# Graph network layer: eight-step rounds whose one half made by a one-hot product goes from 384 to all 512 columns, in seven parts

**Trace summary.** One profiled execution on the slowest core, in us unless ns is written; L12 is line 12 of the kernel. 1 busy time (PEld: TensorE's weight loads), 2 busy tenths in 40 slices (PEclk: granted clock), 3 DMA queues, 4 the chain that ended last, 5 costly groups with the idle time before them and its releaser, 6 DMA issues.

```text
span 979.5 us, 22842 instructions
## 1 busy us (share of the span) xinstructions
PE 926.9 (95%) x6158; PEld 795.4 (81%) x6158; DVE 762.4 (78%) x1863; ACT 604.0 (62%) x1080; POOL 715.2 (73%) x748
## 2 busy tenths in 40 slices
PE   5899999999999999999989999899989999999994
PEld 5578888888888888888878888788878787887883
DVE  5797887787797788878777778678777778778784
ACT  2576566666666656665655655566655666756744
POOL 6777777777777777777777777777777777777722
PEclk8999999999999999999999999999999999999995
DMA  9844344344444434444443444444443433434402
GB/s 213 231 120 111 106 120 122 102 118 117 119 111 120 120 95 120 123 114 107 119 116 94 122 119 112 103 111 111 117 116 93 121 104 107 123 93 119 120 23 67
DMA packets 67153, 112.60 MB, mean 115 GB/s; under 512 B 19657, under 2 KB 43482, under 8 KB 67134
## 3 DMA queue, kind: packets, MB, share of 16 engines
q1 hardware_dynamic: 37934, 59.02, 21.4%
q0 software_dynamic: 23424, 48.02, 19.7%
q10 hardware_dynamic: 5776, 5.34, 2.5%
HBM read 106.51 MB, written 5.79 MB: 115 GB/s over the span
## 4 chain that ended last, share of the span: by engine, by line
PE 48%; POOL 26%; issue 12%; DVE 6%; DMA 3%; ACT 2%; DVEq 1%; POOLq 0%; SPq 0%; ACTq 0%
POOL rows L543 26%; PE bank L715 13%; PE bank L703 9%; PE bank L725 8%; PE bank L739 8%; PE bank L698 4%; DVE src_hot L1264 3%; DMA rows<-p_rows,index 2%; DMA xn<-in_x_dram 1%; PE bank L770 1%; DVEq L1205 1%; ACT th L972 1%; ACT feat L915 1%; PE bank L791 1%; PE bank L781 1%
## 5 line engine op out<-in xcount | busy, mean ns | idle before, releaser
L543 POOL DMA_INDIRECT rows<-p_rows,index x716 | 692.6, 967 | 220.4 <-issue 205.7
L962 ACT ACTIVATE th<-bank 128x512 f32<-128x512 f32 x202 | 120.5, 596 | 326.5 <-PE bank L703 326.4
L725 PEld LDWEIGHTS bank<-w2half,h 128*128 128x128 f32 x1612 | 209.4, 193 | 102.7 <-issue 101.3
L1284 DVE SCALAR_TENSOR_TENSOR h<-th,bank 128x512 f32<-128x512 f32 x202 | 138.1, 684 | 145.5 <-ACT th L962 142.6
L715 PE MATMUL bank<-src_hot,p_high 128*128 128x384 f32 x625 | 221.3, 354 | 6.8 <-DVE src_hot L1264 6.7
L1264 DVE TENSOR_SCALAR src_hot<-src_b,node 128x384 fp32r<-128x384 f32 x625 | 224.8, 424 | 0.0
L725 PE MATMUL bank<-w2half,h 128*128 128x128 f32 x1612 | 217.2, 278 | 0.4 <-ACT bank L978 0.4
L715 PE MATMUL bank<-src_hot,p_low 128*128 128x384 f32 x625 | 210.9, 337 | 0.0
L739 PE MATMUL bank<-hot,h 128*128 128x64 f32 x1612 | 209.4, 273 | 0.5 <-DVE z L1221 0.5
L703 PE MATMUL bank<-feat,left 128*128 128x512 f32 x404 | 209.2, 600 | 0.0
L739 PEld LDWEIGHTS bank<-hot,h 128*128 128x128 f32 x1612 | 198.0, 193 | 0.7 <-issue 0.7
(11 more groups left out here) (155 smaller groups left out, 496.6 us busy)
## 6 DMA issues: line engine op xcount, KB each, us to landing
near<-rel_rows SPq DMA_DIRECT2D x101, 256.0 KB
near<-in_edge_weight_dram SPq DMA_DIRECT2D x100, 200.0 KB
rows<-p_rows,index POOLq DMA_INDIRECT x716
src_b<-src_rows ACTq DMA_DIRECT2D x25, 192.0 KB, 3.7
left<-q_rows SPq DMA_DIRECT2D x101, 32.0 KB
p_rows<-p_out SPq DMA_DIRECT2D x6, 256.0 KB, 3.5
q_rows<-q_out SPq DMA_DIRECT2D x6, 256.0 KB
out_dram<-p_out SPq DMA_DIRECT2D x5, 256.0 KB, 2.6
```

The lines of the kernel that those rows point to most:

```text
L543: nc.gpsimd.indirect_dma_start(rows[:, s, j, :], None, table, bass.IndirectOffsetOnAxis(ap=index[:, s, j:j + 1], axis=0)).then_inc(gathere ...
L725: mm = nc.tensor.matmul(l2_ps[k][:, j * D:(j + 1) * D], h1[:, k, j * TILE:(j + 1) * TILE], w2half[:, :], start=False, stop=True, skip_grou ...
L1284: nc.vector.scalar_tensor_tensor(out=h1[:, k % 2, 0:size], in0=th1[:, k % 2, 0:size], scalar=1.0, in1=pre_bank(h, k)[:, 0:size], op0=ALU.a ...
```

**Starting point.**

| | before |
|---|---|
| time, median of 3 (us) | 979.36 (979.02 to 980.78) |
| profiled execution (us): its own time, its span | 981.39, 979.5 |
| granted clock of TensorE, mean | 0.979 |
| PE, busy us and share | 926.9, 95% |
| PEld (weight loads, beside PE) | 795.4, 81% |
| DVE (VectorE) | 762.4, 78% |
| ACT (ScalarE) | 604.0, 62% |
| POOL (GpSimd), without the pauses between gathers | 715.2, 73% |
| chain that ended last | PE 48%, POOL 26%, issue 12%, DVE 6% |

**Task.**

```
radial = exp(coeff * (distances[:, None] - offsets) ** 2)            # 50 columns
edge_features = concat([x[row], x[col], radial])
h = silu(edge_features @ Wm1 + bm1)
h = silu(h @ Wm2 + bm2)
messages = h @ Wm3 + bm3
out = segment_sum(messages, col, num_segments=3125)                  # col is sorted, row is not
u = silu(concat([x, out]) @ Wu1 + bu1) @ Wu2 + bu2
u = silu(u @ Wi1 + bi1) @ Wi2 + bi2
result = layernorm(x + u)
```

**Modification.** All four tiles of the one half in eight are now made by the one-hot product: its columns go from 384 to 512, and that half has no gather and no transpose left. The 25 blocks are worked in seven parts of three or four blocks (3, 4, 3, 4, 3, 4, 4) instead of five parts of five. VectorE makes a part in each of steps 1 to 7, TensorE sums it one step later, in steps 2 to 7 and step 0. The source numbers are loaded at step 0 instead of step 1, 256 KB instead of 192. VectorE's part is placed at the end of its step, and `update_c` stands later in TensorE's step.

```diff
--- before.py
+++ after.py
@@ -54,8 +54,8 @@
 GT = GROUP // TILE
 SLOTS = 8
 HOT_HALF = 1
-HOT_PARTS = 5
-HOT_TILES = 3
+HOT_PARTS = 7
+HOT_TILES = 4
 FAR = 8191
 
 
@@ -178,7 +178,8 @@
         hot_count = sb("hot_count", [P, 2, WIN])
         node_i = sb("node_i", [P, NB], I32)
         node = sb("node", [P, NB])
-        PART = NB // HOT_PARTS
+        PART = -(-NB // HOT_PARTS)
+        part_blocks = [range(NB * p // HOT_PARTS, NB * (p + 1) // HOT_PARTS) for p in range(HOT_PARTS)]
         HOT_COLS = HOT_TILES * TILE
         src_b = sb("src_b", [P, HOT_COLS])
         src_hot = sb("src_hot", [P, 2, PART, HOT_COLS], F32R)
@@ -710,11 +711,10 @@
                 if not loops(r):
                     pe.wait_ge(low_done, part + 1)
                 pe.wait_ge(src_hot_ready, r * HOT_PARTS + part + 1)
-                for b in range(PART):
+                for n, b in enumerate(part_blocks[part]):
                     for table in (p_high, p_low):
-                        mm = nc.tensor.matmul(bank[7][:, 0:HOT_COLS], table[:, part * PART + b, :],
-                                              src_hot[:, part % 2, b, :], start=part == 0 and b == 0 and table is p_high,
-                                              stop=True, skip_group_check=True)
+                        mm = nc.tensor.matmul(bank[7][:, 0:HOT_COLS], table[:, b, :], src_hot[:, part % 2, n, :],
+                                              start=b == 0 and table is p_high, stop=True, skip_group_check=True)
                 mm.then_inc(hot_summed, 1)
 
             def second_tiles(k, tiles, filled=False):
@@ -796,8 +796,6 @@
 
                 if loops(h) or h < H:
                     first_layer(h, g2, g4, k)
-                if n is not None and k == 5:
-                    update_c(early_run, n)
                 if loops(h) or 1 <= h <= H:
                     second_layer(h - 1, (k - 1) % SLOTS)
                 if k % 2 == 0 and later(h, 4):
@@ -806,8 +804,10 @@
                     sum_over_dst(h - 2, g - 1, (k - 2) % SLOTS)
                 if n is not None and k == 2:
                     update_b(early_run, n)
-                if k >= SLOTS - HOT_PARTS + 1 and (loops(h) or h < SLOTS):
-                    sum_hot(g4, k - (SLOTS - HOT_PARTS + 1))
+                if n is not None and k == 5:
+                    update_c(early_run, n)
+                if k >= 2 and (loops(h) or h < SLOTS):
+                    sum_hot(g4, k - 2)
                 if k == 0 and (loops(h) or h == H - 2):
                     sum_hot(g4 - 1, HOT_PARTS - 1)
 
@@ -978,7 +978,7 @@
                     nc.scalar.activation(l2_ps[k % 2][:, :].rearrange("p (t d) -> p t d", d=D),
                                          b2_all[:, :].rearrange("p (a d) -> p a d", a=1).broadcast_to([P, HT, D]),
                                          ACT.Copy).then_inc(b2_filled, 1)
-                if k == HOT_HALF and (loops(h) or h < SLOTS):
+                if k == 0 and (loops(h) or h < SLOTS):
 
                     if loops(h):
                         act.wait_ge(src_hot_ready, r * HOT_PARTS)
@@ -986,7 +986,7 @@
                                                         HALF * (HOT_HALF % 2) + HOT_COLS].broadcast_to([P, HOT_COLS]))\
                         .then_inc(src_b_loaded, 16)
                 if not loops(h) and h < HOT_PARTS:
-                    bs = slice(h * PART, h * PART + PART)
+                    bs = slice(part_blocks[h].start, part_blocks[h].stop)
                     if h == 0:
                         act.wait_ge(p_done, NCH)
                     nc.scalar.activation(p_high[:, bs, :], p_out[:, bs, :], ACT.Copy).then_inc(high_done, 1)
@@ -1016,7 +1016,7 @@
             act.wait_ge(base_done, 1)
             with act.If(is_fast(act) > 0):
                 for h in range(8):
-                    if h == HOT_HALF:
+                    if h == 0:
                         act.wait_ge(src_stored, 16)
                     step(h, 0, (h + 2) // 4, h)
                 with act.Fori(0, LOOPS - EARLY) as i:
@@ -1260,15 +1260,14 @@
                     dve.wait_ge(hot_summed, r * HOT_PARTS)
                 if part >= 2:
                     dve.wait_ge(hot_summed, r * HOT_PARTS + part - 1)
-                for b in range(PART):
-                    m = nc.vector.tensor_scalar(src_hot[:, part % 2, b, :], src_b[:, :],
-                                                node[:, part * PART + b:part * PART + b + 1], None, ALU.is_equal)
+                for n, b in enumerate(part_blocks[part]):
+                    m = nc.vector.tensor_scalar(src_hot[:, part % 2, n, :], src_b[:, :], node[:, b:b + 1], None, ALU.is_equal)
                 m.then_inc(src_hot_ready, 1)
 
             def split_p(part):
 
                 dve.wait_ge(high_done, part + 1)
-                bs = slice(part * PART, part * PART + PART)
+                bs = slice(part_blocks[part].start, part_blocks[part].stop)
                 nc.vector.tensor_tensor(p_low[:, bs, :], p_out[:, bs, :], p_high[:, bs, :], ALU.subtract).then_inc(low_done, 1)
 
             def step(h, r, g, k, n=None):
@@ -1310,8 +1309,6 @@
                     take_sums(g - 1, 1 - s, b)
                 if not loops(h) and 1 <= h <= HOT_PARTS:
                     split_p(h - 1)
-                if k >= SLOTS - HOT_PARTS and (loops(h) or h < SLOTS):
-                    hot_src(h, r, k - (SLOTS - HOT_PARTS))
                 if n is not None and k == 1:
                     first_silu(early_run, n)
                 if n is not None and k == 4:
@@ -1320,6 +1317,8 @@
                     add_x(early_run, n)
                 if n is not None and k == 7:
                     sum_squares(early_run, n)
+                if k >= 1 and (loops(h) or h < SLOTS):
+                    hot_src(h, r, k - 1)
 
             take_turned()
             center_wi2()
```

**Predicted.** With 24 gathers off GpSimd, rows cease to be the limit and the already full TensorE bounds the kernel: 960 + 60 (products) + 4 (series starts) - 3 (transposes) + 2 (VectorE, source numbers) = 1023 us, range 1009 to 1039.

**After the run.** Run time went up by 2.9%.

The kernel after took 1008.07 us (1006.98 to 1008.94, 4 runs) against 980.07 us (979.02 to 981.12, 4 runs), a ratio of 1.0286 (95% interval 1.0270 to 1.0302): 28 us slower. The profiled execution has a span of 1006.3 us, at a mean granted clock of 0.987 (before: 979.5 us, 0.979).

A forecast was written before the change was run, and what follows sets the result against it.

The forecast's parts named there:

- TensorE alone would stand at 960 us: Whole kernel before, paced by TensorE only: 979.4 us less 13.4 us of row waits and 6 us of slow clock.
- the waits for rows, 13.4 us: Later part of the loop: TensorE runs out of rows gathered ahead and waits 13.4 us in all.
- estimate of slow clock: After waits for rows, TensorE works at the lower clock for a while: four places at 1.6 us each.
- the products: One-hot products at 512 columns take 40 to 55 ns more each; 50 to 69 us, 60 in the sum.
- 34.8 us a round as TensorE's own pace: First half of the loop: TensorE, where nothing holds it up, starts step 1 of a round every 34.8 us.
- products paced by their weight loads: 384-column products limited by weight loads, smaller parts filling pauses: about 970 us; faster had a chance of 0.03.
- seven parts and VectorE's load as pure cost: Seven parts instead of five, with more VectorE work, only add time: +4 us and +2 us in the sum.
- +4 us for two more starts of a series: Two more parts a round on TensorE, each with a slower first product, add about 4 us.
- +2 us for VectorE's load and the later arrival of the source numbers: VectorE some 90% busy, source numbers with one step to land instead of two: 1 to 3 us together.
- 60 - 3: Widening on TensorE: 60 us for wider one-hot products, less 3 us (2.6 estimated) for 24 transposes saved.

**Why the prediction was wrong.**

**The main cause of the outcome.** The kernel became slower because 50 products a round got 512 instead of 384 columns, on TensorE, which was full (95% busy): 55 ns more for each of 1,250 products, 69 us. The widening alone, in five parts and the old order, took 1037.2 us, 57 us more than before (980.2). That is already a balance: leaving out of the kernel before the 24 gathers that the change saves, with nothing widened and the transposes kept, gave 963.2 us, so the gathers are worth 17 us and the widening costs 74. Working the products in seven parts (one at the end of nearly every step) brought it to 1015.9, and the new order (VectorE's compares behind its update work, TensorE's last update product at the end of its step) to 1008.1. The direction was forecast; the size was not: 1023 us with 1009 to 1039 as the range, and 1008.1 came.

**Right: TensorE alone would stand at 960 us.** The prediction took the waits for rows, 13.4 us, and an estimated 6 us of slow clock off the time before. Measured: 963.2 us. (The estimate of slow clock had four places at 1.6 us; the rounds that stand out are three, of 39.4 to 39.8 us.) The step from two nearly equal engines to one limit was read well: the profile page's share of GpSimd in the chain (26%) says that it matters, and the idle time before the transposes (13.7 us) says how much it can give. The granted clock was 0.97 in the stretches of the kernel before that held long waits (500 to 550, 600 to 650, 700 to 750 us) and 1.00 from 50 to 950 us in the kernel after; the mean went from 0.979 to 0.987.

**At the edge of the forecast: the products.** 40 to 55 ns more each were forecast, 60 us were put in the sum. The timelines have 0.175 and 0.232 us a product, so 55 ns or a little more, and 1,250 of them cost 69 us or a little more: the term was some 9 us too small. The section "Step-by-step: what each phase is for" of the Trainium skill's page "TensorE: Matmul & The Clock Gate" puts the gap between streamed matmuls at one cycle for each moving column, and about 2.5 ns on top in its worked case of 512 columns. An estimate from its one cycle a column at 2.4 GHz is 0.160 us for 384 columns and 0.213 us for 512, or 0.42 ns a column. The traces come near that slope (0.43 ns a column) and lie 15 to 18 ns above the estimate at either width, so the measurement decides the price.

**Wrong: 34.8 us a round as TensorE's own pace.** This is the step that failed. The prediction took the rounds of the first half, 34.8 us each, for rounds in which nothing holds TensorE up, and built the new time on them. 34.8 us was the pace where rows did not hold TensorE up, but VectorE did. In these rounds TensorE went through three light steps without one-hot products (about 3 us each), came to step 4, and found VectorE still at the five compares of the first part: in one such round they ended at 168.46 us and the first product started at 168.51, 0.46 us late. With 512 columns in the same five parts the wait grew to 0.78 us and step 4 took 6.57 us against 5.62 of its like. The profile page nearly hides this: it shows 6.8 us of idle time before the products of the high part and 9.6 us before their weight loads (7.5 of it for VectorE), small beside TensorE's 926.9 us busy, and the rows read for the prediction did not include it. With a first part of a single block and five parts still, the undisturbed round fell from 37.80 to 37.1 us, near the 36.98 of seven parts. (That kernel still took 1040.0 us, as its rounds with update work got longer; in the new order it took 1019.3.) The prediction did name a way by which the seven smaller parts would fill pauses within the steps, but only together with products paced by their weight loads, and it left it out of the sum. That half came true: with seven parts, the new order and still 384 columns, the round fell from 34.85 to 34.33 us, two more starts of a series included.

**Wrong: seven parts and VectorE's load as pure cost.** The sum had +4 us for two more starts of a series and +2 us for VectorE's load and the later arrival of the source numbers. The starts are there (the first product of a series takes 0.31 us to the next instead of 0.23, so two more cost 0.17 us a round, 4 us in all). But the parts of three or four blocks lie in the light steps 2 and 3 too, the waits for one-hot matrices fell to 1.8 us in all (14.2 before), and the whole effect of seven parts was -21 us (1037.2 to 1015.9). The +2 us had nothing under it: VectorE never sat idle before a compare, so the source numbers were always there in time, and it was busy for 80% of the kernel after, not for some 90%. The prediction's own figures, 2 to 3 us a round on top of 762.4 us, give about 80% too.

**Missed: the order within the step.** The two moved calls of the diff were not priced at all. Before, TensorE's `update_c` (the update's last product), ahead of the second layer, waited 1.09 us for a silu that VectorE made behind five compares; with both calls put back to their old places in the kernel after, it took 7.8 us more (1015.9 against 1008.1). The part on engine queue depths in "Architectural detail: the array is 16× 32×32, not 1× 128×128", on the same page of the Trainium skill, calls VectorE's queue strict first in, first out. The trace agrees: in the kernel before, five compares started at 818.42 us and the silu behind them at 820.25 us, when the last of them was ending, although TensorE was waiting for it.

**Why the miss looks small.** 1008.1 us is just outside the range, and that is partly luck, as errors of both signs met. The time without waits for rows was forecast 3 us too low (960 against 963.2), and the widening in five parts 17 us too low (60 - 3 against 74: 9 us of it in the products, about 8 in the wait at step 4 that grew from 0.46 to 0.78 us). Against these stand 27 us for the seven parts and VectorE (+6 forecast, -21 measured) and 8 us for the order (nothing forecast). That makes -15 us, from 1023 to 1008.

**The balance by rounds.** Nineteen rounds without update work cost 36.98 instead of 34.85 us, +40 us; the rows' waits that lengthened some of them are gone, -17 us; five update rounds cost 38.7 instead of 38.0 us, +4 us; the first round is 1 us longer and the last steps are 1.5 us shorter. That is 27 us, and the spans differ by 26.8. The 2.13 us a round are, within 0.1, 2.8 for the products and 0.17 for two starts, less 0.11 for a transpose, about 0.5 for the wait at step 4 and 0.17 for a pause after a light step (step 2 keeps one: 4.86 against 4.70 us).

**What stays open.** The pause after a light step was not looked into. How the 7.8 us of the order divide between the two moved calls was not measured. With five parts of 1, 6, 6, 6 and 6 blocks in the new order the kernel took 1019.3 us, so that 18 of the 29 us between five even parts in the old order and the kernel after do not need seven parts; why the other 11 do was seen only in part (a wait of 2.14 us for a part of six compares in the first round, rounds 0.1 to 1.0 us longer).

**What to carry to other kernels.**

A pace that looks undisturbed still has to be compared step with step: where two steps do the same work and one takes 0.6 us more, look for a wait there (here 0.46 us), even if the page calls the engine 95% busy, and a change that moves work between steps can give that back. Price each moved line of a diff, not only the new work: an engine that works in order makes its neighbour wait for whatever was put ahead of the result that it needs, so bulk work that has a step to spare belongs behind it. And before work is moved from one nearly full engine to another, measure what the first can give at most by leaving its part out: here 17 us, against 69 us for the wider products alone.

**What was not expected of the hardware.**

With 384 columns, the seven parts cut TensorE's round from 34.85 to 34.33 us, yet after 388 us the rounds took 36.8 to 37.5 us, the pace of 29 gathers at 1.27 to 1.29 us (a pause between two included). The store of rows gathered ahead, eight halves, hid a gap of about 2.5 us a round for nine rounds (up to 388 us), so that the first 40% of the kernel ran at the pace of TensorE and the rest at that of GpSimd: no single window of this trace shows both limits.
